# Two-layer Mamba, attention and mixture-of-experts kernel: GpSimd's 128x2048 sum moved behind the row fetches

### What does this kernel compute?

```python
x = x + _L0_attn_ref(_layernorm(x), ...)
x = x + _L0_ffn_ref(_layernorm(x), ...)     # the change is in here and in this outer sum
x = x + _L1_attn_ref(_layernorm(x), ...)
x = x + _L1_ffn_ref(_layernorm(x), ...)

# _L0_ffn_ref(hidden_states): attention, then 16 experts of width 512, two per token
hidden = resid + (ctx @ o_w + o_b)
resid = hidden
xt = layer_norm(hidden, ln2_w, ln2_b).reshape(T, D)
logits = xt @ router_w                       # top 2 of 16, capacity 256 rows per expert
xin = jnp.einsum('tec,td->ecd', dispatch, xt)
h = gelu(jnp.einsum('ecd,edf->ecf', xin, fc1_w) + fc1_b[:, None, :])
eout = jnp.einsum('ecf,efd->ecd', h, fc2_w) + fc2_b[:, None, :]
moe_out = jnp.einsum('tec,ecd->td', combine, eout * 0.8)
return resid + moe_out
```

### What does the change do?

One line of GpSimd's program moves: from behind the cast of the index tables to behind the loop over all 16 experts' fetches, directly ahead of the waits for the experts' outputs. Nothing else is different.

```diff
@@ def moe0_pool(e):
             e.wait_ge(moe_iota, 4)
             e.tensor_copy(where, where_int).then_inc(moe_iota, 1)
-            e.tensor_tensor(x2, x1, hidden2, ALU.add).then_inc(x12_ready, 1)
             e.wait_ge(moe_iota, 5)
             e.wait_ge(picks_ready, 1)
             for j in range(2):
...
                 for s in range(ST):
                     e.indirect_dma_start(out=x_exp[:, x % 2, s, :], out_offset=None, in_=xt_dram,
                                          in_offset=bass.IndirectOffsetOnAxis(ap=token_int[:, s * E0 + x:s * E0 + x + 1], axis=0)).then_inc(x_exp_loaded[x % 2], 16)
+            e.tensor_tensor(x2, x1, hidden2, ALU.add).then_inc(x12_ready, 1)
             e.wait_ge(x12_ready, 1)
             e.wait_ge(dram_zeroed, ZEROED)
             e.wait_ge(routed, 2)
```

### Where does the old version spend its time?

How to read it: one execution, slowest core, us unless ns; L and a number is a source line. 1 busy time by engine, 2 the same in 40 slices (tenths; PEclk the granted TensorE clock), 3 DMA queues, 4 the chain that set the end, 5 groups by cost and what they waited for, 6 DMA issues and landing times.

```text
span 1730.3 us, 29298 instructions
## 1 busy us (share of the span) xinstructions
PE 1489.2 (86%) x8522; PEld 691.0 (40%) x8522; DVE 1262.9 (73%) x2865; ACT 939.7 (54%) x1851; POOL 441.4 (26%) x304
## 2 busy tenths in 40 slices
PE   5767566679999999999738568999999999889998
PEld 2222222342343333433337532333434333356665
DVE  8699999658888888886282167888888888044444
ACT  4743333234777777777613242777777777641121
POOL 6479989311110011000125350000110001100000
PEclk9878899975999999999858865999999999879999
DMA  3112222023112112110074243121121111000001
GB/s 79 40 53 81 74 72 75 0 78 76 44 43 55 42 41 54 38 48 16 32 214 61 53 102 83 30 57 43 41 55 38 47 42 28 1 19 19 18 18 34
DMA packets 64436, 88.42 MB, mean 51 GB/s; under 512 B 13656, under 2 KB 47648, under 8 KB 64224
## 3 DMA queue, kind: packets, MB, share of 16 engines
q1 hardware_dynamic: 62320, 83.37, 17.0%
q0 software_dynamic: 2048, 4.20, 1.8%
HBM read 74.36 MB, written 13.17 MB: 51 GB/s over the span
## 4 chain that ended last, share of the span: by engine, by line
PE 69%; DVE 19%; ACT 6%; POOL 2%; issue 2%; DMA 1%; DVEq 0%; SPq 0%; POOLq 0%; ACTq 0%
PE psum_a L1148 16%; PE psum_a L1129 15%; PE psum_b L1117 13%; DVE arena L589 6%; DVE arena L556 4%; PE psum_b L1904 3%; PE psum_a L1904 3%; PE psum_a L309 2%; PE psum_b L1913 2%; ACT psum_a L480 2%; PE psum_a L1913 2%; POOL arena L1656 2%; PE psum_a L1132 2%; DVE extra L1392 1%; ACT arena L1301 1%
## 5 line engine op out<-in xcount | busy, mean ns | idle before, releaser
L1301 ACT ACTIVATE arena<-psum_a 128x512 f32<-128x512 f32 (+3 forms) x1280 | 594.1, 539 | 136.7 <-PE psum_a L1129 72.1
L1392 DVE TENSOR_REDUCE extra<-psum_b 128x1 f32<-128x512 f32 x768 | 488.2, 684 | 59.3 <-PE psum_b L1117 50.9
L1129 PE MATMUL psum_a<-arena 75*128 75x512 bf16 (+3 forms) x1280 | 417.1, 353 | 3.2 <-ACT arena L1301 1.8
L1117 PE MATMUL psum_b<-arena 72*128 72x512 bf16 (+2 forms) x1234 | 399.9, 362 | 3.3 <-DVE extra L1392 2.3
L1148 PE MATMUL psum_a<-arena,extra 128*32 128x512 f32 (+5 forms) x2944 | 312.5, 508 | 1.8 <-ACT arena L1301 1.4
L1389 DVE CUSTOM_DVE_ANT_0 extra<-psum_b,mask_q 128x128 bf16<-128x128 f32 (+3 forms) x512 | 225.1, 487 | 41.5 <-PE psum_b L1117 28.3
L1129 PEld LDWEIGHTS psum_a<-arena 75*128 75x128 bf16 x1280 | 119.1, 98 | 280.6 <-ACT arena L1301 206.7
L1000 POOL TENSOR_TENSOR arena<-arena 128x512 f32<-128x512 f32 x64 | 81.5, 1273 | 399.0 <-ACT arena L1292 268.1
L294 POOL TENSOR_TENSOR arena<-arena,extra 128x1024 f32<-128x1024 f32 x48 | 170.8, 3570 | 41.1 <-DVE arena L589 28.9
L1117 PEld LDWEIGHTS psum_b<-arena 72*128 72x128 bf16 x1234 | 114.3, 99 | 104.8 <-DVE extra L1392 13.6
L1148 PEld LDWEIGHTS psum_a<-arena,extra 128*32 128x32 f32 x2944 | 82.2, 108 | 119.6 <-ACT arena L1301 51.2
(11 more groups left out here) (321 smaller groups left out, 1743.6 us busy)
## 6 DMA issues: line engine op xcount, KB each, us to landing
arena<-q_parts SPq DMA_DIRECT2D x186, 96.0 KB
arena<-k_parts SPq DMA_DIRECT2D x186, 96.0 KB
extra<-c_rows SPq DMA_DIRECT2D x32, 512.0 KB, 3.5
arena<-in_L_ffn_fc_w_dram SPq DMA_DIRECT2D x32, 256.0 KB, 4.9
k_parts<-arena SPq DMA_DIRECT2D x40, 128.0 KB, 2.4
q_parts<-arena SPq DMA_DIRECT2D x24, 128.0 KB, 2.4
arena<-in_L_ffn_w_dram SPq DMA_DIRECT2D x24, 128.0 KB, 2.1
expert_outputs<-arena SPq DMA_DIRECT2D x16, 128.0 KB, 1.8
```

Of the source, the lines that this page charges most:

```text
L1117: m = e.matmul(ps[:, at:at + width], s.mq[0:ROWS, b, i * P:(i + 1) * P], s.mk[0:ROWS, b, c * CW:c * CW + width], start=True, stop=True)
L1129: m = e.matmul(score_bank(p)[:, at:at + width], s.ek[0:ROWS + 3, b, j * P:(j + 1) * P], s.eq[0:ROWS + 3, b, (c + 1) * CW - width:(c + 1) * ...
L1301: m = e.activation(probabilities(s, b, kind, quad, k, width), score_bank(p)[:, at:at + width], ACT.Exp)
L1392: m = e.tensor_reduce(s.mpart[:, i, c:c + 1], ps[:, at:at + length], AX.X, ALU.max)
```

### How long did it take before?

| | |
|---|---|
| time, median of 3 | 1731.21 us (1731.05 to 1731.81) |
| the profiled execution's own time | 1732.06 us |
| its span | 1730.3 us |
| busy: TensorE / VectorE / ScalarE / GpSimd | 86% / 73% / 54% / 26% |
| chain of waits, by engine | TensorE 69%, VectorE 19%, ScalarE 6%, GpSimd 2% |
| the 128x2048 sum, line 1636 | 5.01 us, once, from 871.1 us |
| fetches for the experts, line 1647 | 32, from 905.7 to 961.8 us |
| fetches of the experts' outputs, line 1656 | 32, from 979.8 to 1019.8 us |

### What was predicted before the run?

The prediction took a single file of short VectorE steps to bound the kernel, with TensorE idle 6.01 us behind the slow affine step. It summed 1731.2 - 4.1, with zero for the sum's new place, to 1727.1 us, range 1725.3 to 1728.7.

### What happened to the run time?

Run time stayed within half a per cent, down by 0.25%.

| | before | after |
|---|---|---|
| time, median of 20 runs each | 1733.55 us (1730.56 to 1737.58) | 1728.64 us (1727.34 to 1731.93) |
| ratio, 95% interval | | 0.9975 (0.9966 to 0.9983) |
| the profiled execution's own time | 1732.06 us | 1731.40 us |
| its span | 1730.3 us | 1729.6 us |
| from the third chunk's second affine step to the first fetch of the experts' outputs | 108.03 us | 103.99 us |

The kernel is faster by 0.25%, which is 4.3 us of 1733 (2.9 to 5.9 us by the interval). The last row is taken from the two traces: 979.78 - 871.75 before, and 973.21 - 869.22 after. It is the ruler in all that follows: both ends of it lie on the chain of waits, it spans the old and the new place of the sum, and what happens ahead of it or behind it is not in it.

What follows compares the result with a forecast made beforehand.

Steps and rivals of the forecast that it cites:

- the clock's part: TensorE's granted clock, over the work behind the normalisation: may move the forecast time by a microsecond or two.
- The step falls back from 4.87 to 0.69 us: VectorE's second affine step of the third chunk: 4.18 us shorter, of which 4.1 us was taken to reach the end.
- VectorE is held off while GpSimd's sum runs: At the third chunk's second affine step: VectorE, both operands in SBUF, waits for GpSimd's sum; 4.87 against 0.69 us.
- The same 5.01 us behind the last fetch for an expert costs zero: GpSimd's sum in its new place: ends 12 us before it is needed and does not hold VectorE; counted as zero.
- The sum is 1731.2 - 4.1 = 1727.1 us: Whole kernel: time before of 1731.2 us less the 4.1 us saving gives the forecast of 1727.1 us.
- the base: Whole kernel before the change: the 1731.2 us from which the forecast subtracted its saving.
- being 4 us earlier, the reason that the prediction gave: Behind the affine step: everything comes 4 us earlier, so the clock may rise elsewhere; a microsecond or two.
- The slower way: Experts: moved sum holds VectorE, a copy comes up to 5 us late, TensorE stalls; about 1733 us; slower by over 0.2%: 0.03.

### Why the mechanism was right and the size of the clock's part was wrong

**The main cause, shown.** While GpSimd's 128x2048 sum ran, VectorE did not get on with the second affine step of the third chunk, on which TensorE, the router and all that follows wait; the step was recorded with 4.87 us, and with 0.69 us once the sum was moved. From that step to GpSimd's first fetch of the experts' outputs the program went from 108.03 to 103.99 us, which is 4.04 us of the 4.3 us (2.9 to 5.9 us) that the ratio of 0.9975 (0.9966 to 0.9983) stands for.

**"The step falls back from 4.87 to 0.69 us, and nearly all of it reaches the end; 4.1 us."** Right: 4.04 us. TensorE starts its transposes 4.17 us sooner behind the step's start (0.75 instead of 4.92 us), and 0.13 us is lost on the way to the fetch. That the collision alone was the cause was shown by leaving the sum ahead of the routing but letting it wait for VectorE's last affine step: 104.01 us for the stretch, and a ratio to before of 0.9968 (0.9955 to 0.9982).

**"VectorE is held off while GpSimd's sum runs."** Right, and sharper now. With the sum cut into four, the step took 1.64 us and three steps behind it were held about one quarter each; so GpSimd's instruction keeps VectorE out until it ends, and then they take turns. With GpSimd only writing zeros for 5.55 us in that place, the affine steps kept their 0.69 us; so what held them was a GpSimd instruction that reads SBUF. The Trainium skill, page "SBUF — State Buffer", section "Who interferes with whom", states that the port pair that VectorE and GpSimd share is "an exclusive lock", and that a VectorE instruction with two SBUF inputs contends with a GpSimd instruction that reads SBUF and not with one that only writes it, while casts that run in a two-port mode contend with both. The trace agrees for the affine steps, 4.87 us beside the sum and 0.69 us beside the writes, and two casts were held by the writes (0.68 and 1.85 us instead of 0.28 and 0.29). In which mode the casts ran no trace shows; they take 0.28 and 0.29 us for 128x256, where a copy from PSUM of that size takes 0.42 us.

**"The same 5.01 us behind the last fetch for an expert costs zero."** Right: with the sum left out altogether the stretch was 104.02 us, against 103.99 us with it. VectorE's steps beside it, which have at most one operand in SBUF, kept 0.43 and 0.41 us. The sum itself was a little smaller than read: 4.53 us when undisturbed. The other 0.48 us of the 5.01 us fit GpSimd waiting in its turn, as VectorE's first affine step ran from 871.03 to 871.71 us and the sum was recorded from 871.06 us; this was not tried by itself, but a quarter of the sum was longer than undisturbed in the same way, 1.71 against 1.27 us.

**"The sum is 1731.2 - 4.1 = 1727.1 us; TensorE's clock can move this by a microsecond or two."** This is the step that failed: the saving was sized right, and the clock's term and the base were sized too small. The execution profiled for the kernel after gave back 4.1 us in the second attention, where the granted clock was 0.67 over 20 us in which it was 0.88 before, with TensorE busy all the time, and another 1.3 us behind it, where the clock was 0.91 against 1.00. So where the prediction allowed a microsecond or two, one execution lost 5.4 us on these two stretches. That it can move the time was foreseen; but three other kernels, with the sum left out, with it behind the last affine step, and with zeros written in its place, had as short a stretch and no such loss (0.89 to 0.91 in that place), so being 4 us earlier, the reason that the prediction gave, does not by itself bring it. What decides where the clock rises stays open.

The base was too low as well. 1731.2 us was the median of three executions within 0.8 us of each other, and all three lay in the lower half of what the kernel does: of 20 executions ten took 1730.56 to 1732.30 us and ten 1734.79 to 1737.58 us, with a median of 1733.55 us. The kernel after has 13 of 20 at 1727.34 to 1729.62 us and 7 at 1731.27 to 1731.93 us, median 1728.64 us. The first three of its executions on record (1731.40, 1729.62 and 1731.54 us) have a median of 1731.40 us: three against three show no gain at all, where 20 against 20 show 4.3 us (2.9 to 5.9). The base was 2.3 us too low, and the forecast came out 1.5 us below the median of the kernel after; part of the error cancelled by luck, as the medians differ by 4.9 us and not by 4.1 us. The time should have been forecast as a difference, with a range wide enough for two groups of times 3 to 5 us apart. That the clock makes these groups is not shown: one late execution was profiled, and the others were not.

**The slower way, "the sum in its new place holds VectorE, about 1733 us"**, did not happen: VectorE's steps beside the sum kept 0.43 and 0.41 us, and GpSimd still idled for 12.46 us behind it.

### What carries over to other kernels?

Look in the timeline for a VectorE instruction that is several times longer than its twin of the same shape and ends together with a GpSimd instruction: the difference between the twins is the price, provided that the step is on the chain of waits. The cure need not be to move the GpSimd work far: one wait that sets it behind the critical steps won the same 4.0 us as moving it 85 us down the program, while cutting it into four won about half (2.16 us, one execution). To judge a change of 4 us in 1730, compare the same stretch of the chain in both traces, and take many executions: those of one kernel differed by up to 7.0 us here, and 4.1 us of one went with a later rise of the clock.

### What did the runs show of the hardware that was not expected?

- Small GpSimd instructions hold small VectorE steps on the chain too, and still do in the kernel after: the 128x4 scale step at line 890 took 0.69 us beside an index table being written, and the 128x4 shift step at line 893 0.60 us beside the bf16 cast, where the other chunks' take 0.17 and 0.16 us. Both steps are on the chain, and together that is 0.96 us, ahead of the stretch that was measured. The timeline of the kernel after (moving these was not tried):

```profile
...
862.71 0.17 DVE L890 TENSOR_SCALAR scale_of<-meanvar 128x4 f32<-128x4 f32 x1
...
863.37 0.16 DVE L893 SCALAR_TENSOR_TENSOR shift_of<-meanvar,scale_of 128x4 f32<-128x4 f32 x1
...
866.78 0.68 POOL L1632 IOTA arena<- 128x512 int32 x1
866.81 0.69 DVE L890 TENSOR_SCALAR scale_of<-meanvar 128x4 f32<-128x4 f32 x1
...
867.53 1.04 POOL L1635 CAST extra<-arena 128x1024 bf16<-128x1024 int32 x1
...
867.98 0.60 DVE L893 SCALAR_TENSOR_TENSOR shift_of<-meanvar,scale_of 128x4 f32<-128x4 f32 x1
...
```

- The index table is only written, yet beside it that scale step, with one SBUF tensor as its input, took 0.69 instead of 0.17 us. Where GpSimd wrote zeros in the sum's old place, a cast was held in the same way (1.85 us instead of 0.29), but none of the three affine steps with two SBUF operands (0.69 us).
- In the second attention, over the 20 us that begin 25 us behind the start of the last matmul of line 1048, TensorE's granted clock was 0.88 in the kernel before and 0.67 in the kernel after; it was 0.89 with the sum left out, 0.91 with the sum behind the last affine step, 0.87 with the sum in quarters and 0.91 with zeros written instead. Each is one execution. The 0.67 is that of the execution whose gain did not show in its span.
